# Quantising two of three weight matrices during the first projection instead of during attention

## What was changed

w_gate and w_up are loaded by SyncE's queue right after the projection's own inputs. Their buffers move to the fourth pair of query and key rows and to the attention output; w_down takes the first pair. The steps are split into quarters and put by hand between the cuts of the first projection; w_up's magnitudes, roundings and back-multiplications become attention tasks of high priority, and so do all transposes, whose copies ScalarE makes from the banks of the exponentials. w_down is loaded when group 0 of attention ends and quantised from group 2 on. Two of the four buffers' ones are set by GpSimd before its first work, the others as before.

```diff
+EARLY_KEYS = "gu"
...
+    def copy_turned(self, act, i, out):
+        return self.nc.scalar.activation(dst, out[0:cw, 0:len(starts) * self.rows[k]], ACT.Copy)
...
+    def amax_quarter(self, dve, k, i):
+        if i == 0:
+            dve.wait_ge(self.loaded[k], 16)
+        self.nc.vector.tensor_reduce(self.amax[k][:, blks], blocks(self.w[k][:, cols]), AX.X, ALU.max,
+                                     apply_absolute_value=True).then_inc(self.steps[k], 1)
+    def inverse(self, dve, k):               # three steps: scale, reciprocal, tie down
...
+    def magnitude_quarter(self, act, k, i):
+        act.wait_ge(self.valued[k], i + 1)
+        self.nc.scalar.activation(self.w[k][:, cols], self.v2[k][:, cols], ACT.Abs,
+                                  scale=UP).then_inc(self.mag_made[k], 1)
+    def round_quarter(self, dve, k, i):      # round up and round off of one quarter
+        dve.wait_ge(self.mag_made[k], i + 1)
...
+    def back_quarter(self, pool, k, i):
+        pool.wait_ge(self.steps[k], self.tied[k] + 2 * i + 2)
+        self.nc.gpsimd.tensor_tensor(blocks(self.w[k][:, cols]), blocks(self.v2[k][:, cols]),
+                                     spread(self.s22[k][:, blks]), ALU.mult).then_inc(self.rounded[k], 1)
...
@@ project_first_stage, GpSimd: last_parts
                 nc.gpsimd.tensor_tensor(part[u][:, 2, e, :], ...)
+                if u == 0:
+                    weights.value(pool, "g", i)
+                else:
+                    weights.value(pool, "u", i)
+            if u == 0:
+                for i in range(NCH):
+                    weights.back_quarter(pool, "g", i)
@@ VectorE
-        for u in range(NU):
-            for i in range(NCH):
-                cut(u, i)
-            add_bias(u)
+        for i in range(4):
+            weights.amax_quarter(dve, "g", i)
+        cut(0, 0)
+        weights.inverse(dve, "g")
+        for i in range(1, NCH):
+            cut(0, i)
+            weights.amax_quarter(dve, "u", i - 1)
+        weights.amax_quarter(dve, "u", 3)
+        for i in range(4):
+            weights.round_quarter(dve, "g", i)
+            if i == 1:
+                add_bias(0)
+        weights.inverse(dve, "u")
+        for i in range(NCH):
+            cut(1, i)
+        add_bias(1)
@@ ScalarE
         next_part(0, 3)
+        for i in range(4):
+            weights.magnitude_quarter(act, "g", i)
         first_part(1, 0)
@@ dense_tasks (engine, cost, what it waits for, priority, line of banks)
+    for i in range(4):
+        t["act", "umag", 0, i] = "act", 500, ..., (-3, "umag", i), None
+        t["dve", "uround", 0, i] = "dve", 1120, [("act", "umag", 0, i)] + ..., (-0.8, "uround", i), None
+        t["pool", "uback", 0, i] = "pool", 1050, [("dve", "uround", 0, i)] + ..., (-0.8, "uback", i), None
+    for key in W_KEYS:
+        for i in TURNS_OF[key]:
+            made = {"g": [], "u": [("pool", "uback", 0, 3)], "d": [("pool", "wback", 2, 3)]}[key]
+            at = (-1.2, "wturn", i) if key in EARLY_KEYS else (2.7, "wturn", i)
+            t["pe", "wturn", 0, i] = ("pe", 400, ..., at, "e")
+            t["act", "wturn", 0, i] = ("act", 500, ..., at, "e")
...
-        if n < len(W_KEYS):
+        if n == 0:
             put("sp w", "w", 0, 5000, n + 1, ("act", "out", n, 1))
-    for n in range(len(W_KEYS)):
+    for n in (2,):
...
-        put("dve", "wscale", 0, 3400, 9.1, ("sp w", "w", n, 0), *tail)
+        put("dve", "wscale", 0, 3400, 2.1, ("sp w", "w", 0, 0))
...
-def turn_tasks(t): ...
@@ attend_stage
+            if n == 3:
+                sp.wait_ge(s["e_made"], after("e", "wturn", 0, TURNS_OF["g"][-1]))
...
@@ build
-        weights = Weights(nc, core, "w", slots, ...)
+        weights = Weights(nc, core, "w", (slots[3], outs, slots[0]), ...)
...
                 sp.dma_start(b_v[:, :], ...)
+                for k in EARLY_KEYS:
+                    weights.load(sp, k)
                 for dst, src in consts:
...
             def _(pool):
+                for r in range(2):
+                    nc.gpsimd.memset(qk[r][KROWS:P, 1, :, :]..., ONE_PAIR)...
+                pool.wait_ge(core.sem("aA_k_ones"), 2)
                 project_A.gpsimd(pool)
                 pool.wait_ge(core.sem("pA_rstd_ready"), NT // 2)
-                for r in range(RING):
+                for r in range(2, RING):
```

More of the change, by code:

```diff
@@ L143, in __init__ @@
         self.rounded = {k: core.sem(f"w_rounded_{k}") for k in W_KEYS}
-        self.turned, self.copied = core.sem("w_turned"), core.sem("w_copied")
+        self.tied = {k: 7 if k in EARLY_KEYS else 4 for k in W_KEYS}
         self.turns = []
@@ L178, in value @@
         if i == 0:
-            pool.wait_ge(self.steps[k], 4)
+            pool.wait_ge(self.steps[k], self.tied[k])
         self.nc.gpsimd.tensor_tensor(blocks(v2), blocks(w), spread(self.rinv[k][:, i * n // BLK:(i + 1) * n // BLK]),
@@ L205, in scale_back, with turn @@
                                      ALU.mult).then_inc(self.rounded[k], 1)
-    def turn(self, pe, i, banks):
+    def turn(self, pe, i, out):
         k, starts, cw, _ = self.turns[i]
         pe.wait_ge(self.rounded[k], 4)
-        need(pe, self.copied, i - 1)
         r = self.rows[k]
         for j, c0 in enumerate(starts):
-            ins = self.nc.tensor.transpose(self.bank[0:cw, banks[i % 2], j * r:(j + 1) * r], self.w[k][:, c0:c0 + cw],
-                                           self.ident[0:r, 0:r])
-        ins.then_inc(self.turned, 1)
@@ L218, in copy_turned @@
-    def copy_turned(self, dve, i, banks):
+            ins = self.nc.tensor.transpose(out[0:cw, j * r:(j + 1) * r], self.w[k][:, c0:c0 + cw], self.ident[0:r, 0:r])
+        return ins
+    def copy_turned(self, act, i, out):
         k, starts, cw, dst = self.turns[i]
-        dve.wait_ge(self.turned, i + 1)
-        self.nc.vector.tensor_copy(dst, self.bank[0:cw, banks[i % 2], 0:len(starts) * self.rows[k]]
-                                   ).then_inc(self.copied, 1)
+        return self.nc.scalar.activation(dst, out[0:cw, 0:len(starts) * self.rows[k]], ACT.Copy)
@@ new lines, in quarter @@
+    def quarter(self, k, i):
+        n = self.cols[k] // 4
+        return slice(i * n, (i + 1) * n), slice(i * n // BLK, (i + 1) * n // BLK)
+    def amax_quarter(self, dve, k, i):
+        cols, blks = self.quarter(k, i)
+        if i == 0:
[3 more added lines that the diff above has]
+    def inverse(self, dve, k):
+        nc = self.nc
+        dve.wait_ge(self.steps[k], 4)
+        nc.vector.tensor_scalar(self.s22[k][:, :], self.amax[k][:, :], UP / 6.0, 1e-12 * UP, ALU.mult,
+                                ALU.max).then_inc(self.steps[k], 1)
+        dve.wait_ge(self.steps[k], 5)
+        nc.vector.reciprocal(self.rinv[k][:, :], self.s22[k][:, :]).then_inc(self.steps[k], 1)
+        dve.wait_ge(self.steps[k], 6)
+        nc.vector.tensor_scalar(self.rinv[k][:, :], self.rinv[k][:, :], TIE_DOWN, None,
+                                ALU.mult).then_inc(self.steps[k], 1)
@@ new lines, in magnitude_quarter @@
+    def magnitude_quarter(self, act, k, i):
+        cols, _ = self.quarter(k, i)
+        act.wait_ge(self.valued[k], i + 1)
+        self.nc.scalar.activation(self.w[k][:, cols], self.v2[k][:, cols], ACT.Abs,
+                                  scale=UP).then_inc(self.mag_made[k], 1)
+    def round_quarter(self, dve, k, i):
+        cols, _ = self.quarter(k, i)
+        dve.wait_ge(self.mag_made[k], i + 1)
+        self.nc.vector.scalar_tensor_tensor(self.v2[k][:, cols], self.w[k][:, cols], 1.5, self.v2[k][:, cols],
+                                            ALU.max, ALU.add).then_inc(self.steps[k], 1)
+        dve.wait_ge(self.steps[k], self.tied[k] + 2 * i + 1)
+        self.nc.vector.scalar_tensor_tensor(self.v2[k][:, cols], self.w[k][:, cols], 1.5, self.v2[k][:, cols],
+                                            ALU.max, ALU.subtract, reverse1=True).then_inc(self.steps[k], 1)
@@ L225 @@
+    def back_quarter(self, pool, k, i):
+        cols, blks = self.quarter(k, i)
+        pool.wait_ge(self.steps[k], self.tied[k] + 2 * i + 2)
+        self.nc.gpsimd.tensor_tensor(blocks(self.w[k][:, cols]), blocks(self.v2[k][:, cols]),
+                                     spread(self.s22[k][:, blks]), ALU.mult).then_inc(self.rounded[k], 1)
+TURNS_OF = {"g": range(0, 4), "u": range(4, 8), "d": range(8, 8 + len(F_CHUNKS))}
 class InLine:
@@ L235, in part @@
             self.step(lambda lag, s=s: Tile(s - lag, self.before) if 0 <= s - lag < self.count else None)
-TURN_BANKS = (2, 6)
 def project_stage(nc, core, bank, name, x_sb, x_there, w_sb, consts_there, bias_col, bias_v, tab, prod, turned, ident,
@@ L534, in project_first_stage @@
 def project_first_stage(nc, core, bank, name, x_sb, x_loaded, w_sb, w_qk_loaded, w_v_loaded, ident, ident_loaded,
-                        bias_col, bias_col_loaded, bias_v, bias_v_loaded, parts_dram, vq, qk_first, first_loaded, room):
```

(68 more changed lines are left out.)

## The program it belongs to

```python
def fp4_quant_dequant(x):                      # blocks of 16 along the last dimension
    scale = jnp.maximum(jnp.max(jnp.abs(xb), axis=-1, keepdims=True) / 6.0, 1e-12)
    idx = jnp.searchsorted(_MID, jnp.abs(xb / scale))
    return (_GRID[idx] * jnp.sign(xb / scale) * scale).reshape(shape)

def ffn(x, w_gate, w_up, w_down):              # w_gate, w_up: 704 x 256; w_down: 256 x 704
    h = silu(fp4_linear(x, w_gate)) * fp4_linear(x, w_up)
    return fp4_linear(h, w_down)               # fp4_linear quantises both operands

x = x + dense_attention(layernorm(x));  x = x + ffn(layernorm(x), ...)
x = x + sparse_attention(layernorm(x)); x = x + ffn(layernorm(x), ...)
```

## The kernel as it stood

| what | before |
|---|---|
| time, median of 3 runs | 539.4 us (539.23 to 539.52) |
| profiled execution: its own time, its span | 539.53 us, 537.8 us |
| spans of the 8 cores | 524.4 to 537.8 us |
| busy: TensorE, VectorE, ScalarE, GpSimd | 457.6, 363.4, 228.0, 182.4 us |
| chain of waits: TensorE, VectorE | 61%, 15% of the span |

### Profiler output for the unedited kernel

One profiled execution on the slowest core, in us unless ns is written; L12 is line 12 of the kernel. 1 busy time (PEld: TensorE's weight loads), 2 busy tenths in 40 slices (PEclk: granted clock), 3 DMA queues, 4 the chain that ended last, 5 costly groups with the idle time before them and its releaser, 6 DMA issues.

```text
span 537.8 us, 8465 instructions; the slowest of 8 cores (524.4 to 537.8 us)
## 1 busy us (share of the span) xinstructions
PE 457.6 (85%) x3148; PEld 263.5 (49%) x3152; DVE 363.4 (68%) x745; ACT 228.0 (42%) x439; POOL 182.4 (34%) x230
## 2 busy tenths in 40 slices
PE   2996989997997989799969911999999987889976
PEld 1551333433334456577755611455545544567754
DVE  4357698999997676998754640855464274899771
ACT  3530436776575653434331440115366743343320
POOL 2850100236446142442121562004255641243211
PEclk9986779999899899999989965568699996999997
DMA  7358441202004020000000254772000000000000
GB/s 211 94 154 198 116 95 27 56 1 55 2 1 113 3 79 40 0 1 1 2 0 0 79 175 132 180 187 63 2 5 3 1 0 0 2 1 21 11 20 30
DMA packets 20475, 29.05 MB, mean 54 GB/s; under 512 B 4994, under 2 KB 16898, under 8 KB 19538
## 3 DMA queue, kind: packets, MB, share of 16 engines
q1 hardware_dynamic: 17928, 25.93, 18.0%
q10 hardware_dynamic: 2506, 2.57, 2.0%
HBM read 20.14 MB, written 6.59 MB: 50 GB/s over the span
## 4 chain that ended last, share of the span: by engine, by line
PE 61%; DVE 15%; issue 9%; POOL 4%; SPq 4%; DMA 3%; ACT 3%; POOLq 0%; ACTq 0%
PE bank L1139 16%; PE bank L1595 16%; PE bank L1959 8%; PE bank L2029 5%; DVE aA_nmax L1077 3%; PE bank L693 3%; PE bank L499 3%; PE bank L1988 2%; PE bank L515 1%; SPq L1042 1%; PE bank L1972 1%; SPq L1390 1%; PE bank L2018 1%; POOL fB_hq L1800 1%; POOL pB_part L293 1%
## 5 line engine op out<-in xcount | busy, mean ns | idle before, releaser
L1139 PE MATMUL bank<-qk_qk 99*128 99x512 bf16 (+7 forms) x384 | 94.5, 354 | 14.0 <-DMA qk_qk<-aA_rows 6.3
L1118 ACT ACTIVATE aA_prob<-bank 128x512 f32<-128x512 f32 (+1 forms) x152 | 76.8, 584 | 63.7 <-PE bank L1139 63.2
L1077 DVE TENSOR_REDUCE aA_nmax<-bank 128x1 f32<-128x512 f32 (+3 forms) x152 | 90.2, 651 | 13.4 <-PE bank L1139 12.9
L1595 PE MATMUL bank<-qk_qk 96*32 96x160 bf16 (+8 forms) x784 | 51.6, 277 | 23.9 <-DMA qk_qk<-parts_B 22.3
L1139 PEld LDWEIGHTS bank<-qk_qk 96*128 96x128 bf16 (+1 forms) x384 | 34.7, 101 | 74.1 <-DVE aA_nmax L1077 33.4
L1058 POOL TENSOR_SCALAR_AFFINE_SELECT aA_prob<-aA_prob 128x512 f32<-128x512 f32 x32 | 26.0, 825 | 78.2 <-ACT aA_prob L1118 78.2
L1557 ACT ACTIVATE aB_prob<-bank 128x512 f32<-128x512 f32 (+1 forms) x64 | 33.5, 575 | 25.7 <-PE bank L1595 25.2
L1139 PE MATMUL bank<-aA_prob,vq 128*32 128x512 f32 (+3 forms) x384 | 41.4, 508 | 1.8 <-POOL aA_prob L1058 1.8
L1595 PEld LDWEIGHTS bank<-qk_qk 96*32 96x32 bf16 (+3 forms) x784 | 26.8, 109 | 26.0 <-issue 16.1
L1464 DVE TENSOR_REDUCE aB_nnear<-bank 128x3 f32<-128x480 f32 (+1 forms) x44 | 27.5, 640 | 15.6 <-PE bank L1595 13.8
L1444 POOL TENSOR_SCALAR_AFFINE_SELECT aB_prob<-aB_prob 128x512 f32<-128x512 f32 x32 | 20.3, 635 | 47.8 <-ACT aB_prob L1557 47.8
(11 more groups left out here) (216 smaller groups left out, 897.4 us busy)
## 6 DMA issues: line engine op xcount, KB each, us to landing
qk_qk<-parts_B SPq DMA_DIRECT2D x48, 128.0 KB, 3.1
qk_qk<-parts_A SPq DMA_DIRECT2D x36, 128.0 KB, 3.2
parts_B<-pB_part SPq DMA_DIRECT2D x12, 256.0 KB, 2.3
qk_qk<-pA_part SPq DMA_DIRECT2D x24, 64.0 KB, 2.0
parts_A<-pA_part SPq DMA_DIRECT2D x4, 384.0 KB, 4.3
pB_tab<-rope_d SPq DMA_DIRECT2D x1, 1536.0 KB, 7.4
x_sb<-x SPq DMA_DIRECT2D x4, 256.0 KB, 5.8
out<-x_sb SPq DMA_DIRECT2D x8, 128.0 KB, 1.7
```

The costliest lines, as they stand in the source:

```text
L1077: nc.vector.tensor_reduce(dst, src, AX.X, ALU.max, negate=True).then_inc(s["m_taken"], 1)
L1118: nc.scalar.activation(dst, src, ACT.Exp, scale=SCALE).then_inc(s["e_taken"], 1)
L1139: return nc.tensor.matmul(out, lhsT, rhs, start=start, stop=True, skip_group_check=True)
L1595: return nc.tensor.matmul(out, lhsT, rhs, start=start, stop=True, skip_group_check=True)
```

## On the chip

Slower: a run takes 1.0% more time than it did.

| what | before | after |
|---|---|---|
| time, median | 539.4 us | 544.97 us (9 runs each) |
| ratio to before, 95% interval | 1 | 1.0101 (1.0072 to 1.013) |
| profiled execution: its time, its span | 539.53 us, 537.8 us | 542.95 us, 541.2 us |
| ScalarE's first exponential, median of 8 cores | 55.3 us | 64.9 us |
| GpSimd's last part begins, median of 8 cores | 36.6 us | 48.7 us |

The kernel became 1.0% slower, some 5.4 us, and the eight cores agree on where: the first exponential comes 9.6 us later, the feed-forward network 5.1 us later. In some executions the cores of one half of the chip run at a lower clock and the kernel takes longer; every ratio here compares executions without that, of both kernels side by side, so it can differ a little from the quotient of the medians.

What follows compares the result with a forecast made beforehand. The prediction took TensorE to bound dense attention, falling behind where VectorE quantises weights. Gains of 12 us less 2.5 to 4 us of delay to the first rows gave a net 8 us: 531.5 us, range 526 to 538.

Steps and rivals of the forecast that it cites:

- Gains of 12 us in attention: Dense attention, about 54.6 to 200 us: 4 us idle TensorE, 2 lower clock, 2 tail, 4 transposes, together 12 us.
- idle TensorE at 120 to 140 us: Attention, where VectorE quantises weights and TensorE is busy 16.03 of 20 us: 4 us of idle time gained.
- lower clock: Attention at 120 to 140 us, TensorE's clock down to 0.91: 2 us gained.
- the tail: End of attention, 195 to 200 us, TensorE busy 3.54 of 5, behind GpSimd's w_down steps and transposes: 2 us gained.
- the transposes: 32 TensorE transposes of w_gate and w_up taken from attention: 9.5 us, of which 4 counted, as they partly sit in waits.
- The moved steps delay GpSimd's last part by 5 us: First projection: last parts end about 40.5 instead of 35.4 us; 2.5 to 4 us reach the rows attention waits for.
- VectorE has gaps in the first projection: Most moved steps go where VectorE has gaps, such as 2.39 us before its first cut in the first projection.
- The price of the steps in front: First projection: VectorE's second-half cuts come behind w_gate's rounding and w_up's inverse, near 31 instead of 27.5 us.
- The sum: The forecast's reckoning for attention: 12 us of gains, less 2.5 to 4 us of delay, net 8 us faster.
- w_up's rounding among the first maxima: Start of attention: w_up's rounding stalls the first maxima; claimed only in the case for a slower kernel, without its own size.
- the rival: The strongest case for slower: 5 us delay reaches first rows, w_up's rounding stalls maxima; 541 us; slower given chance 0.17.
- The way to the other side: Whole 5 us delay reaches first rows, w_up's rounding stalls maxima, attention wins back only 4 us: 541 us; slower 0.17.

## Looking back

### Why the prediction was wrong

The forecast was 531.5 us, 8 us faster; the kernel takes 544.97 us, 1.01% slower. The main cause: the quantising steps of w_gate and w_up, where the change puts them, cost 14.3 us, more than the change wins. With all six steps of the two matrices left out the kernel took 529.2 us, ratio 0.9835, that is 8.9 us faster than before; with them it has the ratio 1.0101. Most of this work is VectorE's: 27.4 us in the stretch from 14 to 80 us, where VectorE also makes the cuts (the remainders from which the next bf16 parts are taken) and the first maxima that attention waits for. By 80 us it has done 32 of attention's maxima instead of 54.

- *Gains of 12 us in attention (idle TensorE at 120 to 140 us, lower clock, the tail, the transposes).* Right in kind, a little too large. From one and the same block of 81 matmuls in attention to the feed-forward network the changed kernel needs 83.7 us where the kernel before needed 94.3 (medians of the eight cores; on the two profiled cores 84.0 and 96.3): 10.6 us won. TensorE is busy 19.96 of 20 us at 120 to 140 us, at a clock of 1.00 instead of 0.91, and 4.54 of 5 instead of 3.54 at 195 to 200 us. Of the transposes a part is not won but moved to the front: those of w_up now stand on the chain of waits from 73.8 to 76.6 us. For the whole kernel the gain is the 8.9 us that it shows with the steps left out.
- *The moved steps delay GpSimd's last part by 5 us, and only 2.5 to 4 us of that reach the first exponentials.* This is the step that failed, in its size and in its path. ScalarE's first exponential comes 9.6 us later (55.3 to 64.9 us, medians of the cores); with the steps left out it comes at 55.1 us. The delay itself was larger: VectorE's cuts of the second half came at 40.1 us and not near 31, and GpSimd's last part ended at 50.0 us and not near 40.5. And the forecast took GpSimd's last part and the queue of stores for what sets the first rows, as in the kernel before, where VectorE had them ready at 45.5 us and they waited 4.9 us for the queue. In the changed kernel VectorE makes them only at 59.6 us, and they leave 0.2 us later. With the projection's own parts put back in front of the steps the last part ended at 38.5 us on the profiled core, and the first exponential still came at 63.9 us, because VectorE's roundings then stood ahead of attention's maxima. That kernel took 545.9 us, ratio 1.015. In both orders it was VectorE, late with its maxima, that the exponentials waited for.
- *VectorE has gaps in the first projection that take the moved steps.* Half right: of 23.2 us free from 14 to 80 us, 11 were used. The gap before the first cut, 2.39 us, was not: w_gate landed at 18.1 us, 12.25 us after its issue, the wait there grew to 3.90 us, and the first cut came at 20.6 instead of 16.5 us. The loads themselves hold up nothing else: the kernel before with them added took 540.35 us, ratio 0.9994 (0.9936 to 1.0051).
- *The price of the steps in front.* The sum let w_gate's rounding and w_up's inverse delay the second half's cuts by 3.5 us; the delay was 12.7 (27.5 to 40.1 us). In front the steps are dearer than they were. Whole matrices took 9.7 us for the four roundings (2.71, 2.28, 2.28 and 2.45 us); in quarters beside a busy GpSimd they take 18.9. A quarter alone takes 0.68 us, which makes 10.9 us for the sixteen; the other 8 are meetings with GpSimd's work, in which a quarter took up to 2.36 us. When GpSimd's back-multiplications were held until w_gate was rounded, six of its eight roundings took 0.68 to 0.69 us instead of four; yet the time, of one execution, stayed at 545.4 us, as the multiplications only moved behind them.
- *w_up's rounding among the first maxima.* The sum put it at nothing; it stood in the rival alone. With it left out the kernel took 540.2 us, ratio 1.0014, so it costs 4.7 us.
- *The way to the other side.* Its mechanism, late first rows and w_up's rounding among the maxima, is what happened. That its 541 us comes near is in part luck, as two errors offset each other: the front lost 15.8 us (the block of 81 matmuls starts at 121.0 instead of 105.2 us) and not 5 and a stall, and attention won back 10.6 us and not 4.

The contention was there to be foreseen. The Trainium skill, "SBUF — State Buffer", section "SBUF: two separate sides", says that VectorE and GpSimd share a pair of ports as an exclusive lock, which a VectorE operation with two inputs in SBUF needs against a GpSimd operation that reads SBUF, and that the loser waits for the whole instruction. The trace agrees: the rounding that began at 32.89 us, beside a GpSimd multiplication from 32.33 to 33.77 us, ended at 34.32 us, 0.55 us after it, while a maximum of one SBUF input took its usual 0.67 us beside GpSimd.

What stays open: how the remaining 14.3 - 4.7 = 9.6 us of the steps' cost divide between w_gate's roundings, the block maxima and inverses, the wait for w_gate's load, and GpSimd's and ScalarE's steps, which also stand on the chain (GpSimd from 41.6 to 51.1 us); no run left out VectorE's share alone. An order with w_gate's roundings behind the first exponentials was not measured. Also, a first try at putting the projection in front, in which the planner made new lists for attention, took 550.9 us, ratio 1.0226, and no undisturbed execution of it was traced.

### What to carry to other kernels

Free time of an engine ahead of a stage is only usable as far as the moved work fits before the engine's next urgent task. Add up the moved work and compare it with the free time up to the first point where that engine becomes the limit (here 27.4 us against 23.2, of which 11 were used). Price the moved work beside its new neighbours, since a step on VectorE that meets GpSimd on SBUF can take twice its time (1.43 us instead of 0.68 here). And after moving a wait, ask which engine ends the next one: when GpSimd's last part came early again, VectorE's roundings held the exponentials instead.

### What the runs showed of the hardware

- A VectorE rounding with two SBUF inputs (88 x 512, f32) took 0.68 us alone; nine of the sixteen took 1.01 to 2.36 us, each begun beside a running GpSimd operation. Where the rounding began first, as at 32.17 us, it kept 0.68, and GpSimd's multiplication (same size), which began at 32.33 us, took 1.44 us instead of 1.05. A short VectorE multiplication by a constant (88 x 128) took 0.90 us instead of 0.22 beside GpSimd. VectorE's cuts, which read one input from the banks, kept to 0.74 or 0.75 us.
- TensorE's granted clock was 0.63 at 40 to 50 us, where the engine was busy 4.43 of 10 us, 0.67 at 60 to 80 and 0.83 at 80 to 100 us, where before it was 0.68 (busy 8.48 of 10 us), 0.83 and 1.00 (1.00 is the 2.4 GHz level, 0.50 the 1.2 GHz level). Against the 1.00 instead of 0.91 at 120 to 140 us stand these lower clocks in front.
